# Padding the short matmul operands of a recommendation tower to 128 partitions, and making its first shifted operand on TensorE

## The diff under test

Two things are changed. The weights `wlast_low` of L695, and the weights `wt1d_sb` and the inputs `dense_sb` of the dense inputs' part of the top layer (L708, L762), get 128 partitions in place of 64, 16 and 16, filled with zeros, and the matmuls take all 128. And for the first chunk the store and shift through DRAM are replaced for `z0`: ScalarE lays the gathered fields out four times over (`cyclic`), TensorE transposes seven shifted windows of it into PSUM banks, and VectorE multiplies each by `xdup`. The store itself stays, since `xb` is still read from DRAM.

```diff
-        wlast_low = sb("wlast_low", [H, 2, L], FP32R)
+        wlast_low = sb("wlast_low", [128, 2, L], FP32R)
-        wt1d_sb = sb("wt1d_sb", [DENSE, M_TOP1])
+        wt1d_sb = sb("wt1d_sb", [128, M_TOP1])
-        dense_sb = sb("dense_sb", [DENSE, B])
-        xdup = sb("xdup", [F, N])
+        dense_sb = sb("dense_sb", [128, B])
+        xdup = sb("xdup", [R0, N])
+        cyclic = z[:, 0:2, :, :].rearrange("p s t n -> p (s t n)")[:, 0:DQ * CYCLES * F].rearrange(
+            "p (d c f) -> p d c f", d=DQ, c=CYCLES)
+        shifted = (acc1, acc2, h2, h1, top[:, :, :].rearrange("p m b -> p (m b)"))
...
             store_x(0, 0)
-            shift_x(0, 0)
-            sp.wait_ge(w_split, 2 + 2 * len(SPLIT))
+            sp.wait_ge(x_stored, 16)
+            sp.wait_ge(w_split, 3 + 2 * len(SPLIT))
             for k in range(QUADS):
                 spread_x(0, 0, k)
...
             gather(0, 0, F)
+            pool.wait_ge(cyclic_made, CYCLES)
             gather(1, 0, GATHER[1][1])
...
-            load(wt1d_sb[:, :], wt1[256:K_TOP, :])
+            load(wt1d_sb[:, :], wt1[256:384, :])
...
+            def copy_cyclic(f0, f1, done):
+
+                src = emb[:, f0 * D:f1 * D].rearrange("p (f d) -> p d f", d=D)[:, 0:DQ, :]
+                for c in range(CYCLES):
+                    act.activation(cyclic[:, :, c, f0:f1], src, ACT.Copy).then_inc(done, 1)
+
-            def dup_copy(c):
+            def dup_copy(c, rows=F):
...
-                act.activation(xdup[:, :], dup[0:F, :], ACT.Copy).then_inc(xdup_ready, 1)
+                act.activation(xdup[0:rows, :], dup[0:rows, :], ACT.Copy).then_inc(xdup_ready, 1)
...
             act.wait_ge(early_gathered, 16 * EARLY)
+            copy_cyclic(0, EARLY, early_cyclic)
...
                 copy_rows(k, slice(EARLY, F))
-            dup_copy(0)
+            copy_cyclic(EARLY, F, cyclic_made)
+            dup_copy(0, R0)
...
+            def first_products0():
+
+                dve.wait_ge(xdup_ready, 1)
+                for g in range(G0):
+                    for t in layer0_tiles(g):
+                        rows = R0_FIRST if g == 0 else R0
+                        dve.wait_ge(shift_made, t + 1)
+                        ins = dve.tensor_tensor(z0[0:rows, t, :], shifted[t % len(shifted)][0:rows, :], xdup[0:rows, :], ALU.mult)
+                        if t == layer0_tiles(g)[-1]:
+                            ins.then_inc(z0_ready, 1)
+
...
-                dve.wait_ge(shifted_in, 16 * (c + 1))
+                dve.wait_ge(shifted_in, 16 * c)
...
+            dve.tensor_copy(wlast_low[H:128, :, :],
+                            dense_sb[H:128, 0:2 * L].rearrange("p (t l) -> p t l", l=L)).then_inc(w_split, 1)
...
-            products0(0)
+            first_products0()
...
-                        pe.matmul(acc, wlast_low[:, layer, :], zlast[0:H, :], start=False, stop=False)
+                        pe.matmul(acc, wlast_low[:, layer, :], zlast[:, :], start=False, stop=False)
...
+            def shift(t):
+
+                if t >= len(shifted):
+                    pe.wait_ge(z0_ready, 1 if t == len(shifted) else 2)
+                for i in range(DQ):
+                    fields = cyclic[:, i, :, :].rearrange("p c f -> p (c f)")[:, ROW0 + t:ROW0 + t + R0]
+                    ins = pe.transpose(shifted[t % len(shifted)][0:R0, i * BT:(i + 1) * BT], fields, ident_sb[:, :])
+                ins.then_inc(shift_made, 1)
+
+            pe.wait_ge(early_cyclic, CYCLES)
+            pe.wait_ge(cyclic_made, CYCLES)
             pe.wait_ge(early_copied, COPIES)
             select(0, 0, 0)
+            for t in range(T0):
+                shift(t)
```

More of the change, by code:

```diff
@@ L29 @@
 RING = 5
+CYCLES = 4
 XROWS = RING * F
@@ L160, in build @@
         copied = sem("copied")
+        early_cyclic = sem("early_cyclic")
+        cyclic_made = sem("cyclic_made")
+        shift_made = sem("shift_made")
         sel_ready = sem("sel_ready")
@@ L621, in _ @@
             dve.wait_ge(w_split, 1)
-            dve.tensor_tensor(wlast_low[:, :, :], wlast_sb[0:H, :, :], wlast_high[0:H, :, :].bitcast(FP32),
+            dve.tensor_tensor(wlast_low[0:H, :, :], wlast_sb[0:H, :, :], wlast_high[0:H, :, :].bitcast(FP32),
                               ALU.subtract).then_inc(w_split, 1)
+            dve.tensor_copy(wlast_low[H:128, :, :],
+                            dense_sb[H:128, 0:2 * L].rearrange("p (t l) -> p t l", l=L)).then_inc(w_split, 1)
             for i in range(len(SPLIT)):
@@ L626, in _ @@
             for i in range(len(SPLIT)):
-                dve.wait_ge(w_split, 2 + len(SPLIT))
+                dve.wait_ge(w_split, 3 + len(SPLIT))
                 dve.tensor_tensor(wlow[:, i, :, :], w_stage[:, i, :, :], whigh[:, i, :, :].bitcast(FP32),
                                   ALU.subtract).then_inc(w_split, 1)
-            products0(0)
+            first_products0()
             def step(bt, q, last):
@@ L724, in top_between @@
                     top_layer(TOP_AT.index((q, phase, g)), bt - 1)
+            def shift(t):
[7 more added lines that the diff above has]
+            pe.wait_ge(cyclic_made, CYCLES)
             pe.wait_ge(early_copied, COPIES)
             select(0, 0, 0)
+            for t in range(T0):
+                shift(t)
             pe.wait_ge(w0_ready, 2)
-            pe.wait_ge(w_split, 2 + 2 * len(SPLIT))
+            pe.wait_ge(w_split, 3 + 2 * len(SPLIT))
             for g in range(G0):
@@ L802 @@
     pair = (field * H + np.arange(128) % H).ravel()[:F * H]
-    arrays = {"dense_t": np.ascontiguousarray(np.asarray(inputs["dense_ctx"]).T), "ids": np.asarray(inputs["ids"])}
+    dense_t = np.zeros((128, B), np.float32)
+    dense_t[:DENSE] = np.asarray(inputs["dense_ctx"]).T
+    wt1 = np.zeros((256 + 128, M_TOP1), np.float32)
+    wt1[:K_TOP] = np.asarray(inputs["W_top1"])
+    arrays = {"dense_t": dense_t, "ids": np.asarray(inputs["ids"])}
     for i in range(F):
@@ L808 @@
         w1=np.ascontiguousarray(np.asarray(inputs["L0_rec_W1"])[pair]),
-        w2=np.ascontiguousarray(np.asarray(inputs["L0_rec_W2"])[pair]), wt1=np.asarray(inputs["W_top1"]),
+        w2=np.ascontiguousarray(np.asarray(inputs["L0_rec_W2"])[pair]), wt1=wt1,
         wt2=np.asarray(inputs["W_top2"]), columns=column_vectors(inputs),
```

## The computation

```python
def _cin(x, Ws, bs):                         # x: 1024 x 39 x 16, each W: 128 columns
    F0 = x.shape[1]
    h = x
    outs = []
    for i, (W, b) in enumerate(zip(Ws, bs)):
        Wr = W.reshape(F0, h.shape[1], W.shape[-1])
        z = jnp.einsum('bfd,bgd->bfgd', x, h)
        cur = jax.nn.relu(jnp.einsum('bfgd,fgl->bld', z, Wr) + b[None, :, None])
        if i != len(Ws) - 1:
            h, direct = cur[:, :64], cur[:, 64:]
        else:
            direct = cur
        outs.append(direct)
    return jnp.concatenate(outs, axis=1).sum(-1)

e = jnp.stack([tbl_0[ids[:, 0]], ..., tbl_38[ids[:, 38]]], axis=1)
z = _cin(e, [W0, W1, W2], [b0, b1, b2])
h = jnp.concatenate([z, dense_ctx], axis=1)
h = jnp.maximum(h @ W_top1 + b_top1, 0.0)
h = jnp.maximum(h @ W_top2 + b_top2, 0.0)
y = h @ W_top3
```

## Baseline

| what | value |
|---|---|
| device time, median of 3 (lowest to highest) | 1389.45 us (1388.33 to 1389.77) |
| profiled execution: its own time, and its span | 1385.21 us, 1383.4 us |
| TensorE matmuls busy | 1286.7 us (93%) |
| VectorE busy | 1215.7 us (88%) |
| ScalarE busy | 520.1 us (38%) |
| TensorE idle ahead of L687, waiting for VectorE's zlow | 19.8 us |
| VectorE idle ahead of L585 (zfull), waiting for the transfer of xb | 58.1 us |
| VectorE idle ahead of L591, waiting for ScalarE's zhigh | 20.3 us |
| granted TensorE clock, mean | 0.999 |

### Its profile

The page is one execution under the profiler, slowest core; times in us unless marked ns, Lnnn a source line. Parts: engine busy times, 40 slices in busy tenths (PEclk is TensorE's granted clock), DMA queues, the critical chain, the costliest instruction groups (busy, mean ns, idle before and its releaser), DMA issues.

```text
span 1383.4 us, 13207 instructions
## 1 busy us (share of the span) xinstructions
PE 1286.7 (93%) x4000; PEld 713.5 (52%) x4000; DVE 1215.7 (88%) x1080; ACT 520.1 (38%) x677; POOL 438.0 (32%) x393
## 2 busy tenths in 40 slices
PE   0089999999999999999999999999999999999998
PEld 0045555555555555555555555555555555555554
DVE  1079999899999899989999899998999898998995
ACT  0123533334334353335333343343433353433332
POOL 7671024710446005540157203470054400100000
PEclk9999999999999999999999999999999999999999
DMA  6266666454666455566555456654555654553640
GB/s 140 75 219 219 217 217 196 136 189 150 209 219 204 142 192 189 167 201 216 194 166 170 163 181 218 219 165 161 185 176 189 221 205 159 182 192 129 216 153 1
DMA packets 116180, 247.04 MB, mean 179 GB/s; under 512 B 11330, under 2 KB 23603, under 8 KB 112052
## 3 DMA queue, kind: packets, MB, share of 16 engines
q1 hardware_dynamic: 99508, 240.23, 51.0%
q0 software_dynamic: 9984, 2.58, 2.2%
q10 hardware_dynamic: 6656, 3.84, 1.2%
HBM read 233.83 MB, written 12.78 MB: 178 GB/s over the span
## 4 chain that ended last, share of the span: by engine, by line
PE 60%; DMA 25%; issue 4%; DVE 4%; SPq 3%; POOL 3%; ACT 1%; DVEq 0%; ACTq 0%
PE acc L691 25%; DMA xb<-x_dram 18%; PE acc L674 14%; PE acc L684 8%; DMA x_dram<-xdup 6%; PE acc L687 5%; POOL emb L365 3%; DVE zlow L591 2%; SPq L315 2%; PE acc L696 1%; PE acc L695 1%; DVE z L585 1%; PE dup L663 1%; PE top L713 1%; ACT xdup L445 1%
## 5 line engine op out<-in xcount | busy, mean ns | idle before, releaser
L691 PE MATMUL acc<-z,w_sb 128*128 128x512 f32 x1408 | 659.6, 593 | 5.0 <-DVE z L585 5.0
L585 DVE TENSOR_TENSOR z<-xb,h 128x1024 f32<-128x1024 f32 x384 | 460.8, 1214 | 12.5 <-ACT h L465 10.3
L451 ACT ACTIVATE zhigh<-zfull 128x1024 fp32r<-128x1024 f32 x256 | 270.6, 1057 | 516.0 <-DVE zfull L585 508.0
L691 PEld LDWEIGHTS acc<-z,w_sb 128*128 128x128 f32 x1408 | 265.8, 189 | 226.0 <-issue 201.0
L365 POOL DMA_INDIRECT emb<-in_tbl,idx x312 | 345.5, 1108 | 106.5 <-issue 99.5
L585 DVE TENSOR_TENSOR zfull<-xb,h 128x1024 f32<-128x1024 f32 x256 | 310.7, 1214 | 58.1 <-DMA xb<-x_dram 58.1
L591 DVE TENSOR_TENSOR zlow<-zfull,zhigh 128x1024 fp32r<-128x1024 f32 x256 | 323.1, 1262 | 20.3 <-ACT zhigh L451 20.3
L684 PE MATMUL acc<-zhigh,whigh 128*128 128x512 f32 x512 | 290.0, 566 | 0.0
L674 PE MATMUL acc<-z,w_sb 117*128 117x512 f32 (+1 forms) x448 | 199.5, 596 | 13.5 <-DVE z L574 13.5
L684 PE MATMUL acc<-zhigh,wlow 128*128 128x512 f32 x512 | 201.1, 393 | 0.0
L687 PE MATMUL acc<-zlow,whigh 128*128 128x512 f32 x512 | 162.3, 398 | 19.9 <-DVE zlow L591 19.8
(11 more groups left out here) (56 smaller groups left out, 368.1 us busy)
## 6 DMA issues: line engine op xcount, KB each, us to landing
xb<-x_dram SPq DMA_DIRECT2D x128, 1024.0 KB, 5.6
z<-x_dram SPq DMA_DIRECT2D x32, 1792.0 KB, 9.7
xb<-x_dram SPq DMA_DIRECT2D x32, 768.0 KB, 9.8
x_dram<-xdup SPq DMA_DIRECT2D x32, 390.0 KB
xb<-x_dram SPq DMA_DIRECT2D x64, 128.0 KB, 10.5
emb<-in_tbl,idx POOLq DMA_INDIRECT x312, 2.7
w_sb<-in_w ACTq DMA_DIRECT2D x10, 128.0 KB, 4.3
xb<-in_w ACTq DMA_DIRECT2D x8, 128.0 KB, 4.5
```

What stands on the lines that cost most here:

```text
L451: act.activation(zhigh[:, grp.slot, :, :], zfull[:, grp.wait_slot, :, :], ACT.Copy).then_inc(high_ready, 1)
L585: dve.tensor_tensor(dst, xb[:, 2 * g:2 * g + 2, :], h[:, :].unsqueeze(1).broadcast_to([128, 2, N]), ALU.mult).then_inc(ready, 1)
L691: ins = pe.matmul(acc, w12_sb[:, WHOLE.index((layer, g)), i, :], z[:, grp.slot, i, :], start=(g == 0 and i == 0), stop=False)
```

## Expected

The prediction took a loop of waits over several engines as the bound, with TensorE almost always busy. It summed 12.4 (pairs) + 10.7 (dense layer) + 8 (start) = 31 us saved, so 1358 us, range 1347 to 1369.

## On the chip

The edit saved 2.5% of the run time.

| | before | after |
|---|---|---|
| device time, median (lowest to highest) | 1389.41 us (1388.33 to 1389.77) | 1353.67 us (1352.4 to 1358.29) |
| profiled execution: own time, span | 1385.21 us, 1383.4 us | 1358.29 us, 1356.4 us |
| TensorE matmuls busy | 1286.7 us | 1263.3 us |
| VectorE busy | 1215.7 us | 1214.2 us |
| VectorE idle ahead of its zfull products, for xb | 58.1 us | 56.0 us |

The ratio is 0.975 with an interval of 0.9726 to 0.9774: the kernel became faster by 2.5%. The profiled execution of after is the slowest of its four, 4.6 us above the median, so the two traces differ by 27.0 us of span where the medians differ by 35.7 us.

A forecast was written before the change was run, and what follows sets the result against it.

The forecast's parts named there:

- the first dense layer: Top layer's 16-row matmuls, in the loop: with those behind them 8 x 0.19 = 1.5 us a tile, 10.7 us over seven.
- the start: First chunk: the first shift's 7.34 us transfer and the wait for the store before it go; 8 us kept as gain.
- the excess: Extra time at L695 and L696, read as the cost of changing to a short operand and back, 0.40 us.
- the pair: The 64-row matmul L695 and the 128-row L696 behind it, 0.43 us each; 64 pairs, 25.6 us in all.
- the place: Slower case: the 0.2 us belong to these matmuls' place, not row count; constants and copies outweigh the start; 1393 us, 0.02.
- a loop over several engines: Steady part's chain of waits; TensorE savings count in full only from L687 of group 8, layer 1, to the next select.
- layer 1's pair: L695 and L696 behind layer 1: the one pair per chunk in the loop, 31 x 0.40 = 12.4 us.
- The transposes: New transposes in the first chunk's start: they overlap with VectorE's products.
- The four added copies: First chunk's start: four more copies cost about 1.5 us, at the 0.37 us each of three takes now.
- layer 0 was to start about 10 us earlier: First chunk: layer 0 starts perhaps 10 us earlier without the first shift's transfer and the wait for the store.
- The 2 us taken off: First chunk: of layer 0's 10 us only 8 us kept, since layer 1 still needs xb from the store.
- layer 2's pair: L695 and L696 behind layer 2: outside the loop, where TensorE then waits longer; not in the forecast sum.

## Looking back

### Why the prediction was right, and where its sizes were off

**The main cause.** The change made the kernel faster, 1389.4 to 1353.7 us, through three things of about equal size, each shown alone. Padding the 64-row matmul behind layer 1 gave 12.0 us, padding the 16-row matmuls of the first dense layer 12.0 us, and the start without the first shift's trip through DRAM 9.0 us. The fourth, padding the 64-row matmul behind layer 2, gave 0.6 us (ratio 0.999, interval 0.9979 to 1.0001).

**Why padding helps at all.** The prediction read the excess as the cost of changing between a short and a full operand, not as the cost of short ones. That was right. The two float32r matmuls of the pair took 0.43 us each in the chain of waits where others of their kind take 0.23 us, and the second of them had 128 rows. With the short matmul given twice, the three took 0.43, 0.23 and 0.43 us: 0.20 us at each change. Padded to 128 rows, or only to 96, all took 0.23 us, so the excess belongs to the row count and not to the place. The timeline shows nearly all of it: at a change the weight load of 0.18 to 0.19 us begins together with its matmul, while without a change it begins 0.23 us ahead and is hidden. The Trainium skill states in TensorEngine Tiling (Array Packing), Key Properties, that changing the tiling mode drains the TensorE. The trace fits it, with 0.20 us as the price of one change; that a short operand is such a mode, and that a drain is why the weight load waits, no run here shows. The Trainium skill also says in TensorE: Matmul & The Clock Gate, Why this matters for your kernels, that a matmul of 32 rows takes as long as one of 128; the trace agrees for 64 rows, 0.23 us behind its like.

**Only one pair in two counts.** The prediction said that the kernel runs in a loop over several engines (select on TensorE, copy, store, read of xb, VectorE's products, TensorE's zlow matmuls), and that a saving counts in full only between the zlow matmuls of group 8 of layer 1 and the select. In the kernel before, the chain enters TensorE two groups earlier than that, behind VectorE's zlow and at the zlow matmuls of group 6; those of group 8, at 539.32 us, follow without a wait:

```profile
534.65 1.23 DVE zlow L591
...
535.93 0.74 PE acc L687 x2
```

The pair and the dense layer lie behind both, so the prices stay. The prediction priced layer 1's pair at 31 x 0.40 = 12.4 us and layer 2's at nothing. Measured were 12.0 us and 0.6 us, for the same work taken off TensorE. With layer 2 alone padded, TensorE's wait for zlow rose from 18.8 to 26.8 us; with layer 1 alone padded it was 17.5 us. TensorE is busy for 93% of the span before and after, yet the same saving is worth 12 us at one place and nothing measurable at the other.

**The first dense layer.** It was priced at 1.5 us a tile and 10.7 us in all; 12.0 us were measured, with the 10.7 us inside the interval. It counts since these matmuls stand ahead of the select, in the loop: the seven steps from select to select that hold them fell from 43.38 to 41.74 us on average, 1.6 us each, with these matmuls alone padded.

**The start.** It was put at 8 us, and 9.0 us were measured, within 7 to 12.5 us. The sum came out close, but three of its steps were off. The transposes were to overlap with VectorE's products and so to cost nothing; they add 4.6 us to the chain. The four added copies in the chain were priced at 1.5 us and add 0.61 us. And layer 0 was to start about 10 us earlier; its matmuls start 8.4 us earlier (70.80 to 62.45 us), but then take 6.03 us in place of 8.10 us, so that the first product of layer 1 comes 10.4 us earlier (80.28 to 69.86 us). That these errors nearly cancel is luck. The 2 us taken off because layer 1 still needs xb from the store have another reason: that product waited for ScalarE's h, the output of layer 0, and not for xb. The time went one step later: the store of the second chunk, issued while xb was being read, took 10.38 us where the first chunk's took 4.45 us before, and the second chunk's shift came 2.15 us late. At the third chunk's select 9.1 us were left.

**The sum.** 31 us were forecast, 35.7 us measured, and the four parts alone add up to 33.6 us: 1.3 us more than forecast for the dense layer, 1.0 us for the start, 0.6 us for layer 2's pair, 0.4 us less for layer 1's. The other 2.1 us no run places; they are within the interval of the whole (31 to 38 us).

### What to carry to other kernels

A matmul of few rows (64 and 16 here) between full ones costs two changes of form, one ahead of it and one behind; look for two neighbours in the chain of waits that both take longer than their kind and whose weight loads begin with them, and fill the operand up with zeros (96 rows showed no excess here, nor did layer 0's 14 instructions of 78 and 117 rows, 6.01 us or 0.43 us each, as much as the 128-row float32 ones), or put short ones next to each other. Before a saving on a busy engine is priced, find which stretch of its order lies in the loop that sets the period: of two equal savings here one gave 12 us and the other went into a wait. For a matmul, take the time that it adds in the chain, not its recorded mean, which rose from 498 to 794 ns when the matmul became cheaper.

### What the runs showed of the hardware that was not expected

The longer waits of TensorE had a price at two places of the changed kernel. Of its thirty waits for zlow between 100 and 1310 us, the two longest, 1.84 and 2.07 us, were followed by a granted clock below full speed. Busy time by stretch in that kernel (busy us and count of TensorE, its weight loads, VectorE, ScalarE and GpSimd, then the granted clock, the transfers' share and GB/s):

```profile
440.00:460.00 20.00, 18.16 (x53) 9.59 (x52) 18.32 (x16) 7.77 (x10) 1.27 (x1) 0.91 0.29 102
920.00:940.00 20.00, 17.93 (x47) 8.95 (x46) 17.43 (x16) 6.92 (x9) 1.27 (x1) 0.91 0.24 88
```

Behind the first of them four matmuls of the products with xb (L722, L691 before) took 2.99 us in the chain, behind the second 3.39 us, where they take 1.72 us elsewhere: the slower level, 1.2 GHz in place of 2.4 GHz, for part of the stretch. The profiled execution of the kernel before, whose longest such wait was 1.3 us, shows none between 100 and 1340 us. The length of the wait alone does not decide it, as the kernel padded to only 96 rows, with the start of before, waited up to 1.99 us without; what else does stays open. That the change makes the clock fall more often is not shown: over its four executions the mean granted clock was 0.996 to 0.999, and over thirteen of the kernel before 0.995 to 0.999. The Trainium skill says in TensorE: Matmul & The Clock Gate, Part 1: The HAM clock gate, What's actually happening, that activity releases a throttle which is the default; the trace agrees in so far as the clock fell, between 100 and 1310 us, only behind waits.
